# Early-fusion transformer block: all eight squares behind the third exponentials, sums of squares after the weighted values, first steps reordered

## Chip, cores and metric

One core of one Trainium2 chip runs the whole kernel. The metric is the device time of one execution in microseconds (us), the median over the runs given.

## What is computed

64 images of 224x224x3 are cut into 196 patches each and embedded to 256 channels; 32 text rows are appended, so each sequence has 228 rows. A causal attention block with 16 heads and an FFN with ternary weights follow, both with a residual.

```python
h = einsum('bnd,de->bne', patches, W_embed) + b_embed + pos_embed
h = concatenate([h, txt], axis=1)                      # 64 x 228 x 256
h = h + attn(layernorm(h), Wq, Wk, Wv, Wo, bo)         # 16 heads, causal
h = h + ffn(layernorm(h))                              # d_ff = 1024
# ffn: y = ternary_linear(x, w_up); h = gelu(y); out = ternary_linear(h, w_down)
# ternary_linear(x, w): (x / (sqrt(mean(x*x)) + 1e-8)) @ w_t.T,
#   w_t = sign(w) * (|w| > 0.5 * mean|w|)
```

## The kernel before

Two images are one pair; 32 pairs are worked through by a software pipeline of steps t = 0 to 32 and an ending. In step t the kernel embeds pair t (flag `A`), works on queries, keys, row maxima and values of pair t-1 (`Bm`), on exponentials and weighted values of pair t-2 (`Cc`), and on the output projection and FFN of pair t-3 (`Dd`). The 29 steps t = 3 to 31 have all four. Each step has six rounds k = 0 to 5. Each engine has its own instruction stream, a `step` function that issues its share of each round in an order written by hand. Nothing reorders it: every engine executes in program order and waits on semaphores.

What matters here of a step, for the FFN pair t-3:

- TensorE (PE): round 2 `up` (eight groups of four matmuls), round 3 `down` of block 0, round 4 `down` of block 1, and in round 4 `sum_squares`, eight matmuls that add up the squares over partitions. Round 4 ends with `to_columns(t, "xt", ...)`, the transposes of the normalized rows of the next pair (line 395, `dense<-ident,xn`). They write the PSUM bank that DVE's `final` has to have read.
- ScalarE (ACT): round 2 eight `gelu`, then a load of the exponential's table, the third exponential of the step, the mask seed for the next row scores (`seed`, line 718, `score<-above`), then other copies. `square(m)` (line 740) writes one of four buffers `sq[m % 4]`; from m = 4 on it waits until POOL has added the buffer's earlier content.
- GpSimd (POOL): `causal` masks each block of exponentials (line 1291); `accumulate(m)` (line 1310, `acc`) adds square m, seven per step; `low_sums` (line 1316, `accl`) follows the seventh; `square_roots` (line 1328, `ssq`) is a power of four numbers; `rstd` (line 1343) the same for the next pair's normalization.
- VectorE (DVE): `gelu_lo` (line 995, `gl`), maxima of the scores, moments (lines 1008 and 1012), `mean_squares` (line 1215), `final` (lines 1082 to 1094, with `h<-dense,ssq,h`), `pixels_lo` (line 971), `collect` (lines 981 and 984).

The chain that ties them: squares, `acc`, `accl`, `sum_squares` on PE, `mean_squares` on DVE, `square_roots` on POOL, `final` on DVE, `to_columns` on PE. In the row scores of round k+1 PE waits for the seeds of round k, which ACT (and in rounds 0 and 1 also DVE, line 1041) writes over the bank after the exponential has read it.

PE, ACT and DVE also run a start-up: the first pixels, weights and text are loaded by SyncE's queue, the weights split into high and low parts, and the ternary weights built from `tern` (lines 946 to 966) while steps 0 to 2 run.

Of the kernel before, what the change touches and what calls it, by code (L numbers as in the profile page):

```python
# [73 lines left out]
def build(nc, x, txt, w_embed, b_embed, pos, wqkvo, bo, w_upT, w_downT, out):  # L74
    with ExitStack() as ctx:
# [200 lines left out]
        def _(sp):  # L276
# [5 lines left out]

            load_pixels(0, 0)
# [3 lines left out]
            sp.dma_start(brow, b_embed).then_inc(s_row, 16)  # L287
            sp.dma_start(stage_a, wqkvo).then_inc(s_wa, 16)
# [26 lines left out]
            def step(t, hs):  # L315
                if live(t) and t + 1 < NPAIR:
                    load_pixels(t + 1, 0)
                    load_pixels(t + 1, 1)
                if live(t):

                    if isinstance(t, int) and t == 2:
                        sp.wait_ge(v["tern"], 2)
                        apart(sp)
                    if began(t - 4):
                        sp.wait_ge(s_out, count(32, t - 4, 32))
                        apart(sp)
                    if began(t - 1):
                        sp.wait_ge(s_txt, count(16, t - 1, 16))
                    sp.dma_start(h[RP1:R, hs, 2 * D:4 * D].rearrange("p (b d) -> p b d", b=2),
                                 txt[bass.ds(t * 2, 2)].rearrange("b r d -> r b d")).then_inc(s_txt, 16)  # L330
# [14 lines left out]
        def _(eng):  # L345
# [12 lines left out]
            def embed(pair, m, first, behind):  # L358

                if isinstance(pair, int) and pair == 0 and m == 0 and first == 0:  # L360
                    eng.wait_ge(v["we"], 1)
# [3 lines left out]
                for piece in range(first, behind):  # L365
                    ph, c = divmod(piece, C)
                    if c == 0 and m == 0:
                        eng.wait_ge(s_low[ph], count(1, pair, 1))
                    mov = [q[:, ph].rearrange("p (b c n) -> p b c n", b=2, c=C)[:, :, c] for q in pT]
                    stat = [w[:, 2 * c + ph, m * 128:m * 128 + 128] for w in we]  # L370
                    last = three(o, stat, mov, piece == 0, piece == 2 * C - 1)
                if behind == 2 * C:
                    last.then_inc(pe["emb"], 1)
# [205 lines left out]
            def step(t, hs):  # L579
                u = hs % 2  # L580
                A, Bm, Cc, Dd = live(t), live(t - 1), live(t - 2), live(t - 3)
                for k in range(ROUNDS):
# [32 lines left out]
                    if A and k == 1:  # L615
                        embed(t, 0, 2, 6)
# [63 lines left out]
        def _(eng):  # L680
# [47 lines left out]
            def exponential_table(pair):  # L728

                if began(pair - 1):  # L730
                    eng.wait_ge(a["warm"], pair)
                act(warm[:], shift[0:1], ACT.Exp).then_inc(a["warm"], 1)
# [60 lines left out]

            eng.wait_ge(p["w"], 9)
# [5 lines left out]
            def step(t, hs):  # L800
# [3 lines left out]
                for k in range(ROUNDS):  # L804
# [25 lines left out]
                    if Cc and k in (0, 3, 4):  # L830
                        unscaled(t - 2, k if k < 2 else k - 1)
# [15 lines left out]
                    if Cc and k == 1:  # L847
                        unscaled(t - 2, 1)
                    if A and k == 1:
                        hidden_columns(t, 0)  # L850
                    if A and k == 2:
                        hidden_columns(t, 1)
                    if Dd and k == 2:
                        square(t - 3, 4)
                        square(t - 3, 5)
                    if Cc and k == 3:
                        context_hi(t - 2, 0)
                    if following and k == 3:
                        pixels_hi(t + 1, 0)
                        pixels_hi(t + 1, 1)  # L860
                    if A and k == 5:
# [44 lines left out]
        def _(eng):  # L906
# [28 lines left out]
            def weights_rest():  # L935
                eng.wait_ge(s_row, 16 * 3)
                tt(posb[:], posb[:], brow.rearrange("p (o d) -> p o d", o=1).broadcast_to([R, 2, D]),
                   ALU.add).then_inc(v["w"], 1)
                eng.wait_ge(a["w"], 2)
# [19 lines left out]

            def ternary(i, done):  # L960
                up2, down2 = [z[:].rearrange("p a b -> p (a b)") for z in (wup, wdn)]
                src, dst, w = ((stage_u, up2, 0), (stage_d[0], down2[:, 0:1024], 1),
                               (stage_d[1], down2[:, 1024:2048], 1))[i]
                ts(dst, src, tern[:, 6 + w:7 + w], None, ALU.is_lt).then_inc(v["tbelow"], 1)
# [135 lines left out]
            def step(t, hs):  # L1100
                u = hs % 2
                A, Bm, Cc, Dd = live(t), live(t - 1), live(t - 2), live(t - 3)
                for k in range(ROUNDS):
# [15 lines left out]
                    if Bm:  # L1119
                        maxima_unit(t - 1, k)  # L1120
                    if k == 1:
                        seed(t, k)
                    if t == 0 and k == 2:
                        weights_rest()
# [8 lines left out]
                    if t == 1 and k == 4:  # L1133
                        ternary(1, 0)
                    if t == 2 and k == 2:
                        ternary(2, 2)
# [10 lines left out]
                    if t == 2 and k == 0:  # L1147
                        ternary(0, 1)
# [3 lines left out]
                    if Bm and k == 2:  # L1152
                        maxima_in_queries(t - 1, 1 - u, 0)
                    if A and k == 3:
# [4 lines left out]
                    if A and k == 3:  # L1159
                        eng.wait_ge(v["h"], count(2, t, 2))  # L1160
# [5 lines left out]
                        if began(t - 1):  # L1166
                            eng.wait_ge(p["rstd1"], count(1, t - 1, 1))
                        ts(ve1[:], mv1[:, :, 1:2].rearrange("p j o -> p (j o)"), EPS, None,
                           ALU.add).then_inc(v["ve1"], 1)
                    if Dd and k == 4:  # L1170
# [93 lines left out]
        def _(eng):  # L1264
# [158 lines left out]
```

## Time and profile before

| | us |
|---|---|
| median of 3 runs | 1891.5 |
| lowest and highest | 1889.1 and 1891.72 |
| profiled execution | 1891.8 |
| its span, first to last instruction | 1890.1 |
| PE busy | 1739.6 (92%) |
| DVE busy | 1469.8 (78%) |
| ACT busy | 1353.6 (72%) |
| POOL busy | 907.4 (48%) |

The profiled execution is 1.7 us longer than its span. Busy shares are averages over steps; a PE that is busy is not at its peak, since small matmuls overlap. What a step costs is read from the waits inside it.

### The profile page before, as it was taken

The page shows a single profiled execution, that of the slowest core. Times are in us where ns is not written, and L with a number is a line of the kernel's source. Part 1 is how long each engine was busy: PE and PEld are TensorE (multiplying, and loading weights), DVE is VectorE, ACT ScalarE, POOL GpSimd, SP SyncE. Part 2 cuts the span into 40 slices and gives each one's busy share as a digit, 9 for nine tenths or more (in the row PEclk, how much of TensorE's full clock was granted, in tenths as well). Part 3 has the DMA queues.
Part 4 walks back from the last instruction along what each step waited for, and adds up shares of the span by engine and source line. Part 5 has one row for each costly group of instructions (what it writes and reads, how often), then busy time and mean ns, then how long its engine had stood idle before and what let it go on. Part 6 is the DMA issues. An engine that isn't in the chain of part 4 may idle for free.

```text
span 1890.1 us, 49479 instructions
## 1 busy us (share of the span) xinstructions
PE 1739.6 (92%) x20178; PEld 1405.4 (74%) x20178; DVE 1469.8 (78%) x2625; ACT 1353.6 (72%) x1881; POOL 907.4 (48%) x713
## 2 busy tenths in 40 slices
PE   5779999999999999999999999999999999999876
PEld 5657777777777877777777777787777777777655
DVE  5667887887888787788788788878778878878745
ACT  3357777777777778777777777777877777777753
POOL 2224445555444555444555544455544455554434
PEclk8789999999999999999999999999999999999988
DMA  4010111111111111011111111111101111100000
GB/s 173 27 44 16 50 51 51 52 50 31 35 50 53 50 51 44 24 50 50 51 52 50 31 36 50 53 50 51 46 22 50 50 51 52 49 22 19 23 30 24
DMA packets 64921, 85.60 MB, mean 45 GB/s; under 512 B 14306, under 2 KB 55750, under 8 KB 64440
## 3 DMA queue, kind: packets, MB, share of 16 engines
q1 hardware_dynamic: 64696, 82.44, 14.0%
q8 instruction: 160, 2.62, 0.6%
q14 instruction: 65, 0.53, 0.1%
HBM read 45.03 MB, written 14.94 MB: 32 GB/s over the span
## 4 chain that ended last, share of the span: by engine, by line
PE 32%; DVE 20%; ACT 18%; POOL 15%; issue 13%; DMA 1%; SPq 1%; POOLq 0%; ACTq 0%; DVEq 0%
PE dense L347 17%; PE score L347 10%; POOL acc L1310 7%; ACT pr L711 6%; ACT sq L740 4%; POOL ssq L1328 4%; PE dense L395 3%; ACT g L726 3%; PE pvps L347 2%; DVE st L1008 2%; POOL accl L1316 2%; DVE h L1004 2%; DVE qm L1048 2%; DVE mx L1029 2%; ACT qm L748 2%
## 5 line engine op out<-in xcount | busy, mean ns | idle before, releaser
L1291 POOL TENSOR_SCALAR_AFFINE_SELECT pr<-pr 114x1368 f32<-114x1368 f32 x190 | 255.6, 1345 | 312.3 <-ACT pr L711 312.3
L711 ACT ACTIVATE pr<-score,shift 114x1824 f32<-114x1824 f32 x190 | 338.1, 1780 | 89.1 <-PE score L347 89.1
L1310 POOL TENSOR_TENSOR acc<-acc,sq 128x456 f32<-128x456 f32 x190 | 232.9, 1226 | 45.3 <-ACT sq L740 22.4
L347 PE MATMUL score<-km,qm 32*114 32x228 f32 (+1 forms) x4096 | 204.0, 324 | 50.6 <-ACT score L718 28.3
L995 DVE TENSOR_TENSOR gl<-g 128x456 f16<-128x456 f32 x256 | 227.7, 937 | 21.4 <-ACT g L726 20.9
L347 PEld LDWEIGHTS score<-km,qm 32*114 32x114 f32 x4096 | 158.4, 175 | 94.4 <-issue 45.2
L347 PE MATMUL dense<-wdn,g 128*114 128x256 bf16 x992 | 225.4, 276 | 1.5 <-DVE gl L995 1.3
L347 PE MATMUL dense<-wdn,gl 128*114 128x256 bf16 x992 | 221.6, 273 | 0.0
L347 PE MATMUL score<-qm,km 32*114 32x114 f32 (+1 forms) x4096 | 204.5, 325 | 16.7 <-DVE mx L1029 11.3
L347 PEld LDWEIGHTS score<-qm,km 32*114 32x114 f32 x4096 | 158.9, 175 | 56.6 <-issue 30.7
L347 PE MATMUL pvps<-pr,vp 114*32 114x228 f32 x4048 | 176.3, 315 | 25.1 <-POOL pr L1291 24.7
L786 ACT ACTIVATE cxraw<-pvps 128x456 f32<-128x456 f32 x128 | 70.5, 551 | 171.6 <-PE pvps L347 169.5
L718 ACT ACTIVATE score<-above 114x1368 f32<-114x1368 bf16 (+1 forms) x187 | 187.1, 1000 | 5.9
L1322 POOL TENSOR_TENSOR pw<-ve,exps 114x8 f32<-114x8 f32 x32 | 53.1, 1661 | 252.5 <-DVE ve L1197 252.5
L347 PEld LDWEIGHTS pvps<-pr,vp 114*32 114x32 f32 x4048 | 111.2, 110 | 82.2 <-POOL pr L1291 32.1
L347 PE MATMUL dense<-pT_hi,we_hi 128*128 128x392 f32 x384 | 138.9, 362 | 10.4 <-DVE we_lo L932 10.4
L1025 DVE TENSOR_REDUCE mx<-score 114x4 f32<-114x912 f32 x128 | 140.8, 1100 | 9.9 <-PE score L347 9.9
L347 PE MATMUL dense<-xT_hi,wup 128*128 128x456 f16 x512 | 141.8, 359 | 3.3 <-DVE xT_lo L975 3.3
L726 ACT ACTIVATE g<-dense 128x456 f32<-128x456 f32 x256 | 135.0, 553 | 9.7 <-PE dense L347 6.6
L347 PE MATMUL dense<-xT_lo,wup 128*128 128x456 f16 x512 | 141.2, 358 | 0.0
L740 ACT ACTIVATE sq<-g 128x456 f32<-128x456 f32 x256 | 138.8, 579 | 3.2 <-POOL acc L1310 3.2
L748 ACT ACTIVATE qm<-dense,pmask 128x456 f32<-128x456 f32 x128 | 74.4, 632 | 92.8 <-PE dense L347 92.8
(147 smaller groups left out, 4317.2 us busy)
## 6 DMA issues: line engine op xcount, KB each, us to landing
xin<-x SPq DMA_DIRECT2D x64, 588.0 KB, 4.5
cxraw<-cxraw SPq DMA_DIRECT2D x512, 28.5 KB, 1.8
out<-h SPq DMA_DIRECT2D x64, 228.0 KB
rs<-cxraw SPq DMA_DIRECT2D x256, 28.5 KB, 1.8
h<-txt SPq DMA_DIRECT2D x32, 64.0 KB, 3.1
km<-wqkvo SPq DMA_DIRECT2D x1, 1024.0 KB, 10.9
h<-w_upT SPq DMA_DIRECT2D x1, 1024.0 KB, 11.6
km<-w_embed SPq DMA_DIRECT2D x1, 768.0 KB, 5.3
```

The lines of the kernel that those rows point to most:

```text
L347: return nc.tensor.matmul(*args, **kw)
L711: act(probs(pair, q), score[0:R, :, 0:4 * R], ACT.Exp, bias=shift[:, 0:1], scale=float(HD) ** -0.5).then_inc(a["exp"], 1)
L718: act(*seed_of(t, k, SEEDS["act"][k]), ACT.Copy).then_inc(a["seed"], 1)
L726: act(g[:, m], bank_of("up", m)[:, 0:T2], ACT.Gelu).then_inc(a["gelu"], 1)
L740: act(sq[:, m % 4], g[:, m], ACT.Square).then_inc(a["sq"], 1)
L748: act(qm[:, par, u, m], bank_of("qk", 2 * m)[:, 0:T2], ACT.Copy, scale=pmask[:, par:par + 1]).then_inc(a["q"], 1)
L786: act(raw[:, k % 2].rearrange("p y s -> p (y s)"), pvps[:, 0:T2], ACT.Copy).then_inc(a["raw"], 1)
L995: tt(gl[:, m], g[:, m], hi_view(g[:, m]), ALU.subtract).then_inc(v["gl"], 1)
L1025: nc.vector.tensor_reduce(mx[:, 1, 1, 32 - 16 * third:128:32], score[0:R, :, 0:2 * R], AX.X, ALU.max)
L1291: nc.gpsimd.affine_select(out=blocks, in_=blocks, compare_op=ALU.is_ge, fill=0.0, base=0, pattern=[[0, 4], [0, n], [1, R]], channel_multip ...
L1310: tt(acc[:], sq[:, 0] if m == 1 else acc[:], sq[:, m % 4], ALU.add).then_inc(p["acc"], 1)
L1328: tt(ssq[:, 1], ssq[:, 0], exps[:, 1], ALU.pow).then_inc(p["ss"], 1)
```

## The change

Four streams get another order within the steady step:

1. ACT: none of the squares stands between the gelus. All eight stand behind the third exponential and its seed: two, a copy of hidden columns, four, and two at the head of round 3. `unscaled(t-2, 1)` moves ahead of the second exponential, and the pixel copies ahead of `context_hi` in round 3.
2. POOL: no accumulation ahead of the third mask; six behind it, the seventh and `low_sums` behind the mask of round 3, behind `rstd`.
3. PE: `sum_squares` moves behind the weighted values of round 4. One piece of `embed` (three matmuls) moves from round 1 to round 0.
4. DVE: `collect(0)` moves behind the moments; in round 4 `context_lo`, `mean_squares` and `final` come ahead of `pixels_lo`.

In the first steps the activation table is loaded by a one-element copy before the pixels arrive, the text of pair 0 is requested ahead of the attention weights, the first embedding starts with high-by-high products, and splitting the attention weights and building the ternary weights move to other places of DVE's stream. The code of the ending is unchanged.

```diff
@@ SyncE
+            load_text(0, 0)
             sp.dma_start(stage_a, wqkvo).then_inc(s_wa, 16)
...
@@ TensorE
+                if pair == 0 and m == 0:
+                    ph = first // C
+                    eng.wait_ge(a["w"], 1)
+                    eng.wait_ge(a["pix"], ph + 1)
+                    for piece in range(first, behind):
+                        mm(o, stat(0, piece), mov(0, piece), start=(piece == 0), stop=False)
+                    eng.wait_ge(s_low[ph], 1)
...
                     if Dd and k == 4:
-                        sum_squares(t - 3)
                         down(t - 3, 1, 0)
                     if A and k == 5:
                         queries_keys(t, 0)
                     weighted_values(*values_of(t, k))
+                    if Dd and k == 4:
+                        sum_squares(t - 3)
                     scores_columns(*columns_of(t, k), score_emptied(t, k, True))
...
-                        embed(t, 0, 0, 2)
+                        embed(t, 0, 0, 3)
...
-                        embed(t, 0, 2, 6)
+                        embed(t, 0, 3, 6)
@@ ScalarE
+            eng.wait_ge(v["w"], 1)
+            act(warm[:], shift[0:1], ACT.Copy).then_inc(a["warm"], 1)
...
                         for m in range(8):
                             gelu(t - 3, m)
-                            if 3 <= m < 7:
-                                square(t - 3, m - 3)
                         exponential_table(t - 3)
...
-                    if Cc and k in (0, 3, 4):
+                    if Cc and k in (0, 1, 3, 4):
                         unscaled(t - 2, k if k < 2 else k - 1)
...
-                    if Cc and k == 1:
-                        unscaled(t - 2, 1)
                     if A and k == 1:
                         hidden_columns(t, 0)
+                    if Dd and k == 2:
+                        square(t - 3, 0)
+                        square(t - 3, 1)
                     if A and k == 2:
                         hidden_columns(t, 1)
                     if Dd and k == 2:
-                        square(t - 3, 4)
-                        square(t - 3, 5)
-                    if Cc and k == 3:
-                        context_hi(t - 2, 0)
+                        for m in range(2, 6):
+                            square(t - 3, m)
@@ VectorE
-                    if Bm:
+                    if t == 0 and k == 5:
+                        absolute_sum(0)
+                        absolute_sum(1)
+                    if Bm and not (t == 1 and k == 4):
                         maxima_unit(t - 1, k)
+                    if t == 1 and k == 5:
+                        ternary_below(0)
...
                     if t == 0 and k == 4:
-                        absolute_sum(0)
-                        absolute_sum(1)
+                        attention_weights()
...
-                    if Cc and k == 3:
-                        collect(t - 2, 0)
                     if A and k == 3:
...
+                    if Cc and k == 3:
+                        collect(t - 2, 0)
+                    if Cc and k == 4:
+                        context_lo(t - 2, 0)
                     if Dd and k == 4:
                         mean_squares(t - 3)
-                    if Cc and k == 4:
-                        context_lo(t - 2, 0)
+                        final(t - 3, (hs + 1) % 4, 0)
                     if A and t + 1 < NPAIR and k == 4:
                         pixels_lo(t + 1, 0)
-                    if Dd and k == 4:
-                        final(t - 3, (hs + 1) % 4, 0)
...
+                    if t == 1 and k == 5:
+                        ternary(0, 1)
@@ GpSimd
-                    if Dd and k == 2:
-                        accumulate(t - 3, 1)
-                        accumulate(t - 3, 2)
-                        accumulate(t - 3, 3)
...
                     if Dd and k == 2:
-                        for m in range(4, 8):
+                        for m in range(1, 7):
                             accumulate(t - 3, m)
+                    if Dd and k == 3:
+                        accumulate(t - 3, 7)
                         low_sums(t - 3)
```

POOL's stream in rounds 2 to 4 of a steady step, before (`pr` are the exponentials that `causal` masks):

```order
L1291 AFFINE_SELECT pr<-pr 114x8x114
L1310 TENSOR_TENSOR acc<-acc,sq 128x456 x4
L1316 TENSOR_TENSOR accl<-acc 128x456
L1343 TENSOR_TENSOR rstd<-ve,exps 114x4
L1291 AFFINE_SELECT pr<-pr 114x4x342
L1328 TENSOR_TENSOR ssq<-ssq,exps 114x4
```

The same stretch after the change (the lines of the changed file are some 40 higher):

```order
L1330 AFFINE_SELECT pr<-pr 114x8x114
L1349 TENSOR_TENSOR acc<-sq 128x456
L1349 TENSOR_TENSOR acc<-acc,sq 128x456 x5
L1378 TENSOR_TENSOR rstd<-ve,exps 114x4
L1330 AFFINE_SELECT pr<-pr 114x4x342
L1349 TENSOR_TENSOR acc<-acc,sq 128x456
L1355 TENSOR_TENSOR accl<-acc 128x456
L1367 TENSOR_TENSOR ssq<-ssq,exps 114x4
```

Before, three accumulations stood ahead of this stretch; now all seven lie in it, and `accl` has moved behind `rstd` and the next mask.

PE's stream in round 4, before, from the last part of `sum_squares` (`onesb`) on:

```order
L347 MATMUL dense<-onesb,accl 114x1
L347 MATMUL dense<-wdn,g 114x256
L347 MATMUL dense<-wdn,gl 114x256
L347 MATMUL pvps<-pr,vp 32x228 x4
L347 MATMUL pvps<-pr,vp 32x114 x4
L347 MATMUL score<-qm,km 114x114 x4
```

After the change, from the last of `down`'s first part on:

```order
L351 MATMUL dense<-wdn,gl 114x256
L351 MATMUL pvps<-pr,vp 32x228 x4
L351 MATMUL pvps<-pr,vp 32x114 x4
L351 MATMUL pvps<-pr,vp 32x228 x4
L351 MATMUL pvps<-pr,vp 32x114 x4
L351 MATMUL dense<-onesb,acc 114x1
L351 MATMUL dense<-onesb,accl 114x1
```

The matmul that needs `accl` now stands between the weighted values and the column scores of round 4; the parts of `down` and the transposes `xt` are queued behind it.

ACT's stream around the third exponential, before:

```order
L726 ACTIVATE g<-dense 128x456
L740 ACTIVATE sq<-g 128x456
L726 ACTIVATE g<-dense 128x456
L732 ACT_TABLE_LOAD
L732 ACTIVATE warm<-shift 1x1
L711 ACTIVATE pr<-score,shift 114x1824
L718 ACTIVATE score<-above 114x4x228
L792 ACTIVATE hT<-dense 128x392
L740 ACTIVATE sq<-g 128x456 x4
L786 ACTIVATE cxraw<-pvps 128x456
```

After:

```order
L750 ACTIVATE g<-dense 128x456 x8
L755 ACT_TABLE_LOAD
L755 ACTIVATE warm<-shift 1x1
L735 ACTIVATE pr<-score,shift 114x1824
L742 ACTIVATE score<-above 114x4x228
L763 ACTIVATE sq<-g 128x456 x2
L815 ACTIVATE hT<-dense 128x392
L763 ACTIVATE sq<-g 128x456 x6
L809 ACTIVATE cxraw<-pvps 128x456
```

The first square has moved from between the gelus to behind the seed, and eight squares instead of four stand ahead of the copy `cxraw` of round 3.

## Rows read from the trace of the kernel before

**Rows 1.** Head of the page.

```profile
span 1890.1 us, 49479 instructions
```

**Rows 2.** PE in order of time, one step: start us, us, instruction, idle before and releaser.

```profile
821.68 1.05 PE L347 MATMUL score<-km,qm 32*114 32x228 f32 x24 [0.56 <-DVE score L1041]
...
829.77 1.05 PE L347 MATMUL score<-km,qm 32*114 32x228 f32 x24
...
836.55 0.55 PE L347 MATMUL dense<-xT_lo,wup 128*128 128x456 f16 x2
...
842.46 1.04 PE L347 MATMUL score<-km,qm 32*114 32x228 f32 x16 [0.56 <-ACT score L718]
...
851.35 0.22 PE L347 MATMUL dense<-onesb,acc 128*114 128x1 bf16 x1
...
851.80 0.30 PE L347 MATMUL dense<-wdn,g 128*114 128x256 bf16 x1
...
853.61 1.37 PE L347 MATMUL pvps<-pr,vp 114*32 114x228 f32 x32 [0.75 <-POOL pr L1291]
854.96 1.05 PE L347 MATMUL score<-qm,km 32*114 32x114 f32 x24
...
858.50 0.27 PE L347 MATMUL dense<-wdn,gl 128*114 128x256 bf16 x1
859.13 0.97 PE L395 MATMUL dense<-ident,xn 114*128 114x114 f32 x8 [0.36 <-DVE h L1094]
```

**Rows 3.** ACT in order of time, the same step.

```profile
837.69 0.57 ACT L726 ACTIVATE g<-dense 128x456 f32<-128x456 f32 x1
...
839.67 1.76 ACT L711 ACTIVATE pr<-score,shift 114x1824 f32<-114x1824 f32 x1
841.47 0.93 ACT L718 ACTIVATE score<-above 114x912 f32<-114x912 bf16 x1
```

**Rows 4.** POOL in order of time, the same step.

```profile
843.37 5.07 POOL L1310 TENSOR_TENSOR acc<-acc,sq 128x456 f32<-128x456 f32 x4 [0.76 <-ACT sq L740]
848.52 1.31 POOL L1316 TENSOR_TENSOR accl<-acc 128x456 f16<-128x456 f32 x1
851.15 1.02 POOL L1343 TENSOR_TENSOR rstd<-ve,exps 114x4 f32<-114x4 f32 x1 [1.32 <-DVE ve L1168]
852.14 1.42 POOL L1291 TENSOR_SCALAR_AFFINE_SELECT pr<-pr 114x1368 f32<-114x1368 f32 x1
854.96 2.62 POOL L1328 TENSOR_TENSOR ssq<-ssq,exps 114x4 f32<-114x4 f32 x1 [1.41 <-DVE ssq L1215]
```

**Rows 5.** DVE in order of time, the same step.

```profile
828.68 0.87 DVE L1041 CAST score<-above 114x684 f32<-114x684 bf16 x1 [3.13 <-ACT pr L711]
...
846.80 1.56 DVE L981 RECIPROCAL rs<-rs 128x228 f32<-128x228 f32 x1
```

**Rows 6.** POOL in step 31, which prepares no further pixels.

```profile
1748.68 1.32 POOL L1328 TENSOR_TENSOR ssq<-ssq,exps 114x4 f32<-114x4 f32 x1 [1.41 <-DVE ssq L1215]
```

**Rows 7.** ACT in the ending, eight squares of pair 30 in a row.

```profile
1848.93 1.99 ACT L740 ACTIVATE sq<-g 128x456 f32<-128x456 f32 x4
...
1854.15 0.58 ACT L740 ACTIVATE sq<-g 128x456 f32<-128x456 f32 x1 [0.71 <-POOL acc L1310]
```

**Rows 8.** First steps in order of time, DVE, PE and POOL.

```profile
18.95 2.29 DVE L940 TENSOR_TENSOR wa_lo<-km,wa_hi 128x2048 fp32r<-128x2048 f32 x1 [2.84 <-ACT wa_hi L807]
...
23.50 1.40 DVE L1008 BATCH_NORM_STATS2 st<-h 114x6 f32<-114x256 f32 x4 [1.01 <-DMA h<-txt]
...
98.92 1.05 PE L347 MATMUL score<-qm,km 32*114 32x114 f32 x24 [2.21 <-DVE mx L1029]
...
122.45 1.02 POOL L1343 TENSOR_TENSOR rstd<-ve,exps 114x4 f32<-114x4 f32 x1 [10.32 <-DVE ve L1168]
```

**Rows 9.** Chain of work of the first steps: start us, us, what.

```profile
27.44 3.32 DVE tern L946 x2
```

**Rows 10.** Stretches: us, busy us (instructions) per engine, granted clock, DMA share, GB/s.

```profile
803.30:859.10 55.80, 53.49 (x628) 43.22 (x629) 45.14 (x82) 42.35 (x60) 28.64 (x23) 1.00 0.15 45
```

More of the change, by code:

```diff
@@ L281, in load_pixels, with load_text @@
                 sp.dma_start(xin[:, ph], x[pair, :, ph]).then_inc(s_pix[ph], 16)
+            def load_text(t, hs):
+                sp.dma_start(h[RP1:R, hs, 2 * D:4 * D].rearrange("p (b d) -> p b d", b=2),
+                             txt[bass.ds(t * 2, 2)].rearrange("b r d -> r b d")).then_inc(s_txt, 16)
             load_pixels(0, 0)
@@ L326, in step @@
                         apart(sp)
[L327 removed]
+                    if t > 0:
                         sp.wait_ge(s_txt, count(16, t - 1, 16))
[L329 to L330 removed]
+                        load_text(t, hs)
                 if live(t - 2):
@@ L358, in embed @@
             def embed(pair, m, first, behind):
-                if isinstance(pair, int) and pair == 0 and m == 0 and first == 0:
-                    eng.wait_ge(v["we"], 1)
                 if first == 0:
@@ L364, in embed, with mov, stat @@
                 o = bank_of("emb", m)[:, 0:TP].rearrange("p (b n) -> p b n", b=2)
-                for piece in range(first, behind):
+                def mov(i, piece):
                     ph, c = divmod(piece, C)
[L367 to L371, printed above, removed]
+                    return pT[i][:, ph].rearrange("p (b c n) -> p b c n", b=2, c=C)[:, :, c]
+                def stat(i, piece):
+                    ph, c = divmod(piece, C)
+                    return we[i][:, 2 * c + ph, m * 128:m * 128 + 128]
+                if pair == 0 and m == 0:
[5 more added lines that the diff above has]
+                    eng.wait_ge(s_low[ph], 1)
+                    for piece in range(first, behind):
+                        mm(o, stat(0, piece), mov(1, piece), start=False, stop=False)
+                    eng.wait_ge(v["we"], 1)
+                    for piece in range(first, behind):
+                        last = mm(o, stat(1, piece), mov(0, piece), start=False, stop=(piece == 2 * C - 1))
+                else:
+                    for piece in range(first, behind):
+                        if piece % C == 0 and m == 0:
+                            eng.wait_ge(s_low[piece // C], count(1, pair, 1))
+                        last = three(o, [stat(i, piece) for i in range(2)], [mov(i, piece) for i in range(2)],
+                                     piece == 0, piece == 2 * C - 1)
                 if behind == 2 * C:
@@ L728, in exponential_table @@
             def exponential_table(pair):
-                if began(pair - 1):
-                    eng.wait_ge(a["warm"], pair)
+                eng.wait_ge(a["warm"], count(1, pair, 1))
                 act(warm[:], shift[0:1], ACT.Exp).then_inc(a["warm"], 1)
@@ L860, in step @@
                         pixels_hi(t + 1, 1)
+                    if Cc and k == 3:
+                        context_hi(t - 2, 0)
                     if A and k == 5:
@@ L938, in weights_rest, with attention_weights @@
                    ALU.add).then_inc(v["w"], 1)
+            def attention_weights():
                 eng.wait_ge(a["w"], 2)
@@ L958, in ternary_bounds, with ternary_parts, ternary_below @@
                 eng.wait_ge(v["tbound"], 4)
+            def ternary_parts(i):
+                up2, down2 = [z[:].rearrange("p a b -> p (a b)") for z in (wup, wdn)]
+                return ((stage_u, up2, 0), (stage_d[0], down2[:, 0:1024], 1),
+                        (stage_d[1], down2[:, 1024:2048], 1))[i]
+            def ternary_below(i):
+                src, dst, w = ternary_parts(i)
+                ts(dst, src, tern[:, 6 + w:7 + w], None, ALU.is_lt).then_inc(v["tbelow"], 1)
             def ternary(i, done):
[L961 to L964, printed above, removed]
+                src, dst, w = ternary_parts(i)
                 eng.wait_ge(v["tbelow"], done + 1)
@@ L1133, in step @@
                     if t == 1 and k == 4:
+                        ternary_below(1)
                         ternary(1, 0)
-                    if t == 2 and k == 2:
-                        ternary(2, 2)
                     if Cc and k == 0:
@@ L1146, in step @@
                         pixels_lo(t, 1)
-                    if t == 2 and k == 0:
-                        ternary(0, 1)
                     if Dd and k == 2:
@@ L1153, in step @@
                         maxima_in_queries(t - 1, 1 - u, 0)
+                    if t == 2 and k == 2:
+                        ternary_below(2)
+                        ternary(2, 2)
                     if A and k == 3:
@@ L1156, in step @@
                         hidden(t, hs, 1)
-                    if Cc and k == 3:
-                        collect(t - 2, 0)
                     if A and k == 3:
+                        if t == 1:
+                            maxima_unit(t - 1, 4)
                         eng.wait_ge(v["h"], count(2, t, 2))
```

5 lines of the change are left out of this document (3 added, 2 removed).

## The prediction

> **What bounds the kernel now.** The head of the page gives a span of 1890.1 us [rows 1]; the profiled execution took 1891.8, 1.7 more, and the median of the three runs is 1891.5, so the sums below are made on 1891.8 and hold for the median within 0.3. The steps have one length, and the stretch of one of them is 55.80 us with PE busy for 53.49 at a granted clock of 1.00, which is 2.4 GHz [rows 10]. So PE is nearly full, and what a reordering can win or lose in a step is what PE waits. Next I read PE in order of time [rows 2]. It waits at four places: row scores of round 1 at 821.68 (0.56, for DVE's seed), row scores of round 3 at 842.46 (0.56, for ACT's seed), weighted values of round 4 at 853.61 (0.75, for POOL's mask) and transposes `xt` at 859.13 (0.36, for DVE's `final`). Together 2.2 us of a step. Last I read who stands behind each wait.
>
> - At 842.46 it is ACT: last gelu at 837.69, table load, exponential 839.67, seed 841.47 to 842.40 [rows 3].
> - At 853.61 it is POOL: `rstd` at 851.15, behind a wait for DVE, then the mask from 852.14 to 853.56 [rows 4].
> - At 859.13 it is `ssq` on POOL, 854.96 to 857.58, with DVE's `final` behind it [rows 4]. The sums for it were in no hurry: `accl` was done at 849.83 [rows 4] and PE used it at 851.35 [rows 2].
>
> **The change, part by part.** I follow the step of the rows; all its times up to round 2 stay as they are.
>
> *The piece of embedding.* Its three matmuls move into round 0, where PE has 0.56 to spare [rows 2]: nothing as long as they fit. In round 2 PE then comes sooner to its row scores, but these wait for DVE's seed, which ends at 828.68 + 0.87 = 829.55 [rows 5], and they started at 829.77 [rows 2]. The gain is between 0 and 0.2; I take 0, since the exponential ahead of that seed now has a copy in front of it.
>
> *No squares between the gelus.* The last gelu then waits for PE alone. The last matmuls of `up` run from 836.55 to 837.10 [rows 2], so it starts at 837.15 instead of 837.69 [rows 3]. The table load, the exponential and the seed follow 0.55 sooner, the seed ends at 841.85, and the row scores of round 3 start at 841.9. The wait of 0.56 is gone. This is the good side.
>
> *All squares behind the seed.* Four squares take 1.99, 0.5 each [rows 7]. The first starts at about 841.8, the second ends at about 842.85, and POOL can start the first addition at 842.9. Additions follow each other by (848.52 - 843.37) / 4 = 1.29 [rows 4]. Before, three of the seven were done under the gelus, where POOL had nothing else, and only four stood here. Now six do: 842.9 + 6 x 1.29 = 850.65. `rstd` comes then, not at 851.15: its input is ready, since `collect`, at least the 1.56 of its reciprocal [rows 5], now stands behind the moments. One `rstd` later (0.99, [rows 4]) the mask runs from 851.65 to 853.07, and the weighted values start at 853.1, 0.5 sooner than at 853.61. Up to here the step has won half a microsecond, and the bound of this wait is POOL's seven-deep queue.
>
> *The seventh addition and `accl`.* They stand behind that mask: 853.1 + 1.29 = 854.4, plus 1.31 for `accl` [rows 4] is 855.7. PE is through with the weighted values 1.35 after their start (853.61 to 854.96, [rows 2]), at 854.45. The next instruction in its stream is `sum_squares`, which needs `accl`. PE stands for 1.3 us, a wait that the kernel before has not. The eight matmuls take 0.45 (851.35 to 851.80), then column scores and three parts of `down` take 3.65 (854.96 to 858.61) [rows 2]: 855.75 + 0.45 + 3.65 = 859.85, and `xt` starts at 859.9 instead of 859.13. Queued behind the wait are the column scores, the exponential that reads them, `down` and `xt`, and with `xt` the queries and keys of the next pair; none is hidden.
>
> *`final` ahead of `pixels_lo`.* `ssq` took 2.62 with DVE subtracting beside it [rows 4]. In step 31, which has no such subtraction, the same instruction took 1.32 [rows 6]. So the old wait at `xt` goes away: sums at 856.2, `ssq` done by 857.8, `final` one microsecond later, before PE comes at 859.9. If `ssq` were to stay at 2.62, `final` would end at about 860.2 and cost 0.3 more. The Trainium skill (GPSIMD Engine Reference, 8. Key points) says that GpSimd shares its SBUF interfaces with VectorE and that instructions with two SBUF inputs contend; by that rule `ssq` shortens as in step 31, and the seventh addition and `accl`, now beside DVE's `context_lo`, may instead lengthen.
>
> *Sum of a step.* -0.55 at the seed, nothing of it kept at the mask beyond 0.5, then +1.3 of new wait, 0 for `sum_squares` (moved, not added), -0.36 and a rounding of the old `xt` wait: 859.9 - 859.13 = +0.75. Bounds: if one of the two squares ahead of the first addition ran under the seed, everything behind it came 0.5 sooner, giving +0.25; a `ssq` of 2.62 gives +0.3 more, +1.05. I take 0.75, since every price is that of the same instruction in the same surroundings. It is paid in each of 29 steps (3 to 31): 21.8. Step 31 had no such old wait and pays 0.3 more, step 32 has neither `rstd` nor pixels and pays some 0.3. Together +22.4.
>
> *ACT in round 3.* Eight squares in a row take, in the ending, from 1848.93 to 1854.73, 5.8 us instead of 4, because from the fifth on each waits for additions [rows 7]. Here they end at about 847.6, so the exponential of round 3 starts near 847.9 and its seed ends near 851. PE waits about 1 us for it ahead of the row scores of round 4. That lies under the wait for the mask at 853.1 with 0.3 to spare, so it costs nothing; without that cover it would.
>
> *First steps.* In step 0 DVE's moments started at 23.50 after 1.01 of waiting for the text, and the 2.29 of `wa_lo` stood ahead of the hidden rows [rows 8]. With the text early and `wa_lo` later that is 3.3, provided the first embedding is as much earlier, for which the table load and the high parts are taken out of its path. Behind the moments 3.32 of absolute sums [rows 9] are exchanged for the 2.29 of `wa_lo`: 1.0. In step 2 PE waited 2.21 for maxima that stood behind the ternary weights [rows 8]; these move into DVE's idle time: 2.2. Also in step 2 `rstd` at 122.45 waited for DVE [rows 8]; `collect` no longer stands ahead: at least 1.56 [rows 5], I take 1.9. Sum 8.4; bounds 4.5 (only the last two and half of the first) and 13 (half as much again, if the waits behind these in steps 0 to 2 shrink too).
>
> **Total.** 1891.8 + 22.4 - 8.4 = 1905.8, say 1906. With +0.25 and 13: 1891.8 + 7.3 + 0.6 - 13 = 1886.7. With +1.05 and 4.5: 1918.4.
>
> **The rivals.** *Slower, as above* (0.58): 1906, own range 1895 to 1918.
>
> *Faster: `accl` is there when PE comes* (0.20). If POOL's queue is 1.3 us shorter than I work out, PE runs from 853.1 through 1.35 + 0.45 + 3.65 to `xt` at 858.6, and the step is 0.5 shorter: 1891.8 - 15 - 8.4 = 1868. Half of that already decides: with `accl` at 855.2 a step costs only 0.25 and first steps and steady steps cancel. For it: ten POOL instructions are priced from four neighbours, and these lie partly beside other DVE work than before. Against it: nothing in the new order starts the first addition sooner. A partial case gives 1878 to 1888.
>
> *No difference* (0.12): the new wait is some 0.5 shorter and eats what the first steps give: 1892.
>
> *ACT is the bound* (0.06). If the exponential of round 3 is later than 847.9 by more than the 0.3 to spare, POOL, PE and the next exponential slide together: 0.3 more per step, 1915.
>
> *PE's clock falls* (0.04). The new waits of 1 and 1.3 us are longer than any in the steady step, where the clock stood at 1.00 [rows 10]. If 3 us of each step ran at 1.2 GHz, they would hold 1.5 less work: 29 x 1.5 more, 1950. The Trainium skill (TensorE: Matmul & The Clock Gate, Part 1) has the clock throttled by default and released by activity; against it, the rest of each step is dense.
>
> **How the numbers follow.** The forecast is the likeliest case, 1906. The range of 8 in 10 is 1880 to 1918: it leaves out the clock, the end of the ACT case and most of the full faster case. 0.2%, 3.8 us, is about what this measurement tells from no change. Slower 0.68 (the first case, ACT and clock), same 0.12, faster 0.20.
>
> **What would show it.** Right: last gelu of a step 0.5 sooner and the wait of row scores on ACT's seed in round 3 gone; a new wait of PE of about 1.3 us at `dense<-onesb,acc` (or its weight load) for POOL's `accl`; `ssq` at 1.0 to 1.4 us; no wait of `xt` for DVE; a step of 56.5 us instead of 55.8; `rstd` of step 0 some 3.3 us sooner. Wrong: `sum_squares` without a wait, additions at a pitch below 1.2, or a step under 55.8 us.

## The result and the profile after

The changed kernel takes 1941.91 us, the median of 4 runs (1940.71 to 1946.31), beside 1891.61 for the kernel before on the same chip (1889.1 to 1892.29): ratio 1.0273, 95% interval [1.0254, 1.0291]. It is slower, as forecast, but by 50 us and not by 14, and outside the range that I gave. The profiled execution took 1946.31.

The head of its page, to be read beside [rows 1]:

```profile
span 1944.6 us, 49481 instructions
...
PE 1784.9 (92%) x20178; PEld 1452.9 (75%) x20178; DVE 1431.2 (74%) x2625; ACT 1367.4 (70%) x1882; POOL 869.1 (45%) x713
```

The span is 54.5 us longer, and PE is busy for 45 us more with the same number of instructions. Work that nobody added can only be work that ran slower. So after the head the first view is the stretches with their granted clock, which answer to [rows 10]. Columns: stretch, its length, busy us (instructions) of PE, PE's weight loads, DVE, ACT and POOL, granted clock, DMA share, GB/s. First two whole steps, an early and a late one, then three short pieces of the late one:

```profile
181.27:237.75 56.48, 53.56 (x640) 43.42 (x636) 43.76 (x81) 42.84 (x59) 27.48 (x23) 1.00 0.15 45
...
814.70:872.74 58.04, 55.20 (x640) 45.07 (x636) 43.83 (x81) 42.80 (x59) 27.40 (x23) 0.97 0.14 44
```

```profile
869.90:873.30 3.40, 2.08 (x53) 1.68 (x44) 1.22 (x3) 2.19 (x5) 2.34 (x3) 1.00 0.00 0
873.30:876.70 3.40, 3.40 (x24) 3.33 (x17) 2.51 (x5) 3.10 (x2) 1.65 (x2) 0.51 0.18 56
876.70:880.10 3.40, 3.40 (x44) 3.06 (x43) 2.06 (x5) 0.99 (x2) 3.40 (x5) 0.99 0.29 84
```

A step of 55.80 became 56.48 at full clock and 58.04 with a piece at 1.2 GHz in it: from 873.30 to 876.70 PE has no idle time at all, and gets 24 instructions done, where the next stretch of that length has 44. The granted clock falls like this once in every steady step from 409 us on, and before that once, at 238.4. The kernel before has no such stretch between 136 and 1791 us.

Then PE in order of time, which answers to [rows 2]:

```profile
846.03 1.05 PE L351 MATMUL score<-km,qm 32*114 32x228 f32 x24 [0.40 <-DVE score L1073]
...
859.59 1.06 PE L407 MATMUL dense<-ident,hT 128*114 128x128 f32 x8 [0.41 <-ACT hT L815]
...
867.09 1.05 PE L351 MATMUL score<-km,qm 32*114 32x228 f32 x24 [0.53 <-ACT score L742]
...
869.21 1.37 PE L351 MATMUL pvps<-pr,vp 114*32 114x228 f32 x32
...
871.90 0.19 PE L351 MATMUL dense<-onesb,acc 128*114 128x1 bf16 x1 [1.32 <-POOL accl L1355]
...
877.68 0.95 PE L418 MATMUL dense<-ident,xn 114*128 114x114 f32 x8
```

PE stops for 1.32 us at the sums of squares, right ahead of the slow stretch. The waits for the seed ahead of round 3's row scores, for the mask at `pvps` and for DVE's `h` at the transposes `xt` are gone. The wait of 0.56 for DVE's seed has moved from round 1 to round 2 and is 0.40 there. Two are new, for ACT's `hT` and for the seed of round 4. POOL in the same step, for [rows 4]:

```profile
859.14 1.15 POOL L1349 TENSOR_TENSOR acc<-sq 128x456 f32<-128x456 f32 x1 [0.85 <-ACT sq L763]
860.44 6.35 POOL L1349 TENSOR_TENSOR acc<-acc,sq 128x456 f32<-128x456 f32 x5
866.75 1.02 POOL L1378 TENSOR_TENSOR rstd<-ve,exps 114x4 f32<-114x4 f32 x1
867.74 1.42 POOL L1330 TENSOR_SCALAR_AFFINE_SELECT pr<-pr 114x1368 f32<-114x1368 f32 x1
869.12 1.18 POOL L1349 TENSOR_TENSOR acc<-acc,sq 128x456 f32<-128x456 f32 x1
870.38 1.38 POOL L1355 TENSOR_TENSOR accl<-acc 128x456 f16<-128x456 f32 x1
872.74 1.03 POOL L1367 TENSOR_TENSOR ssq<-ssq,exps 114x4 f32<-114x4 f32 x1 [0.98 <-DVE ssq L1254]
```

Six additions from 859.14 to 866.75 are 1.27 apiece, then `rstd`, the mask, the seventh addition and `accl` until 871.76: the queue that the forecast wrote down, in its order. `ssq` takes 1.03 instead of 2.62. ACT, for [rows 3] and [rows 7]:

```profile
853.39 0.55 ACT L750 ACTIVATE g<-dense 128x456 f32<-128x456 f32 x1 [0.22 <-PE dense L351]
...
857.15 0.94 ACT L742 ACTIVATE score<-above 114x912 f32<-114x912 bf16 x1
858.02 1.04 ACT L763 ACTIVATE sq<-g 128x456 f32<-128x456 f32 x2
...
863.00 0.58 ACT L763 ACTIVATE sq<-g 128x456 f32<-128x456 f32 x1 [0.71 <-POOL acc L1349]
```

The seed starts 3.76 behind the last gelu, where it was 3.78 [rows 3], and now the gelu waits for PE alone.

In the first steps the moments of step 0 start at 19.89 instead of 23.50, against [rows 8]. In step 2 the row scores that stood at 132.50 stand at 127.42. The wait of 2.21 for maxima at 98.92 is gone: the same column scores start at 96.24 without one. One of 0.59 is new ahead of the column scores of round 4:

```profile
96.24 1.05 PE L351 MATMUL score<-qm,km 32*114 32x114 f32 x24
...
123.06 1.05 PE L351 MATMUL score<-qm,km 32*114 32x114 f32 x24 [0.59 <-DVE mx L1061]
127.42 1.05 PE L351 MATMUL score<-km,qm 32*114 32x228 f32 x24 [2.37 <-ACT score L742]
```

**The sum of the two traces.** From one `ssq` to the next, over the 28 full intervals, after is 56.5 us longer; the time up to the first `ssq` is 3.4 shorter and the rest 1.4 longer: 54.5. Steps at full clock are 56.38 to 56.48 instead of 55.81, 28 x 0.57 = 16; the other 40 come with the low clock, 24 intervals of 58.0 or more (1.64 each) and one of 57.62, whose own stop at `accl` is only 0.72. My theory after this reading: the move of the squares makes the wait, and the wait makes the clock fall. The rival: the clock falls for a reason of its own (the sum of all idle time near there, or something in the first steps), and the wait is beside it.

### The profile page after: what moved, and what is told of

Read it like the earlier page. It is cut to its first block, busy times and chain, and to the rows that moved or that the text cites. A ratio compares the mean times of both kernels' runs of the same rounds, so it can differ in the third digit from the quotient of the medians.

```text
span 1944.6 us, 49481 instructions
## 1 busy us (share of the span) xinstructions
PE 1784.9 (92%) x20178; PEld 1452.9 (75%) x20178; DVE 1431.2 (74%) x2625; ACT 1367.4 (70%) x1882; POOL 869.1 (45%) x713
## 3 DMA queue, kind: packets, MB, share of 16 engines
q8 instruction: 160, 2.62, 0.6%
## 4 chain that ended last, share of the span: by engine, by line
PE 31%; issue 23%; ACT 19%; POOL 19%; DVE 5%; DMA 1%; SPq 1%; POOLq 0%; ACTq 0%; DVEq 0%
PE dense L351 22%; POOL acc L1349 10%; ACT pr L735 9%; PE score L351 7%; POOL pr L1330 4%; ACT xn L789 3%; ACT sq L763 3%; POOL pw L1361 3%; POOL accl L1355 2%; DVE score L1073 1%; ACT L755 1%; PE dense L418 1%; DMA xin<-x 1%; DVE nb L1109 1%; ACT g L750 1%
## 5 line engine op out<-in xcount | busy, mean ns | idle before, releaser
L1330 POOL TENSOR_SCALAR_AFFINE_SELECT pr<-pr 114x1368 f32<-114x1368 f32 x190 | 276.9, 1458 | 632.6 <-ACT pr L735 632.6
L351 PE MATMUL dense<-wdn,g 128*114 128x256 bf16 x992 | 263.6, 305 | 1.5 <-DVE gl L1027 1.3
L351 PE MATMUL dense<-wdn,gl 128*114 128x256 bf16 x992 | 257.1, 299 | 0.0
L1349 POOL TENSOR_TENSOR acc<-acc,sq 128x456 f32<-128x456 f32 x190 | 220.9, 1163 | 22.8
L1027 DVE TENSOR_TENSOR gl<-g 128x456 f16<-128x456 f32 x256 | 156.0, 640 | 19.8 <-ACT g L750 5.7
L351 PEld LDWEIGHTS dense<-wdn,g 128*114 128x114 bf16 x992 | 147.8, 149 | 13.2 <-issue 2.6
L1055 DVE TENSOR_REDUCE mx<-score 114x4 f32<-114x912 f32 x64 | 70.8, 1106 | 112.3 <-PE score L351 112.3
L1057 DVE TENSOR_REDUCE mx<-score 114x4 f32<-114x912 f32 x128 | 140.8, 1100 | 14.2 <-PE score L351 14.1
L351 PEld LDWEIGHTS dense<-wdn,gl 128*114 128x114 f16 x992 | 146.6, 148 | 0.0
```

The lines of the kernel that those rows point to most:

```text
L351: return nc.tensor.matmul(*args, **kw)
L1027: tt(gl[:, m], g[:, m], hi_view(g[:, m]), ALU.subtract).then_inc(v["gl"], 1)
L1055: nc.vector.tensor_reduce(mx[:, 0, 1, 16:128:32], two(0), AX.XY, ALU.max)
L1057: nc.vector.tensor_reduce(mx[:, 1, 1, 32 - 16 * third:128:32], score[0:R, :, 0:2 * R], AX.X, ALU.max)
L1330: nc.gpsimd.affine_select(out=blocks, in_=blocks, compare_op=ALU.is_ge, fill=0.0, base=0, pattern=[[0, 4], [0, n], [1, R]], channel_multip ...
L1349: tt(acc[:], sq[:, 0] if m == 1 else acc[:], sq[:, m % 4], ALU.add).then_inc(p["acc"], 1)
```

## The experiments

Ratios are to the kernel before, on the same chip. A fill is a run of matmuls on data that lies there anyway, with a result that nothing reads.

**1. The wait filled.** In `sum_squares`, behind the wait for the freed bank and ahead of the one for `accl`:

```
+                if pair < P:
+                    for n in range(12):
+                        mm(ps[0:R, 256:512], hi_view(g[:, n % NFF, 0:R]), wdn[:, n % NFF], start=True, stop=True)
```

> The changed kernel with twelve more matmuls (128x114 by 128x256, results unused) on PE between the weighted values of round 4 and the wait for accl, which fill the 1.32 us that PE stands there. They add work and remove none. Theory C (clock): the new wait of PE makes the granted clock fall to 1.2 GHz behind it in most steps, and that is what makes a step 58.0 us instead of 56.4. Filled, the clock stays at 1.00 and a step is 56.4 us throughout: 24 steps by 1.6 us less, about 1901 us. Theory P (path): the time is lost on POOL's path and behind it, whatever the clock does: steps stay at 58.0 us, about 1942 us.

Measured 1901.3 us (1897.24 to 1905.07), ratio 1.0063 [1.0046, 1.008]. One step:

```profile
800.00:856.35 56.35, 54.80 (x642) 44.68 (x641) 43.75 (x82) 42.82 (x60) 27.47 (x22) 1.00 0.15 45
```

PE has more to do than in the changed kernel and the kernel is 41 us faster. The clock stays at 1.00 in every steady step. So the clock costs some 40 us. 56.35 is also the step that the change leaves when the clock stays up: 0.55 more than before.

**2. Sums of squares behind round 4's column scores.** PE meets `accl` 1.05 us later:

```
+                    scores_columns(*columns_of(t, k), score_emptied(t, k, True))
                     (sum_squares stands here)
-                    scores_columns(*columns_of(t, k), score_emptied(t, k, True))
```

> The changed kernel with sum_squares on PE behind the column scores of round 4 instead of ahead of them; nothing else moves. PE then reaches it 1.0 us later and waits about 0.35 us for accl instead of 1.32. Theory C: no fall of the clock in the steady steps, and the step is shorter by the wait covered (0.98 us) until final holds xt (0.2 us): about 55.6 us, 29 steps, total about 1881 us. Theory P: the path accl, sums, mean squares, ssq, final, xt sets the step, so the gain is small (under 0.3 us a step): about 1935 us or more.

Measured 1901.74 us (1897.59 to 1905.01), ratio 1.0064 [1.0049, 1.008]. Steps are 56.40 at full clock. The clock was as expected, the 1881 was a miss. What PE waited for between 400 and 1500 us (in total, times, longest):

```profile
PE dense L351 <- DVE aT_lo L1007: 14.1, 20, 0.7
...
PE dense L351 <- POOL accl L1355: 5.8, 20, 0.3
```

One microsecond less at `accl`, and 0.7 that was not there before at `aT_lo`, which stands on DVE behind `final`, which hangs on the sums of squares. By this reading the sums must be both late enough for POOL and early enough for DVE.

**3. The first steps alone**, on the kernel before: table loaded and text requested early, `wa_lo`, ternary weights and absolute sums moved, the first embedding in three pieces at step 0 only.

> The kernel before with the changes of the first steps alone (table load, text, first embedding, attention and ternary weights); all steady orders as before. The prediction's sum was -8.4 us: 1883 us. The trace of the changed kernel has the row scores of round 5 in step 2 at 127.42 instead of 132.50, 5.1 us sooner, but part of that is collect behind the moments, which this kernel leaves out (at least 1.6 us): by it 1886 to 1889 us.

Measured 1886.91 us (1883.36 to 1888.67, 12 runs), ratio 0.9982 [0.9973, 0.9991]. The first `ssq` comes at 177.29 instead of 184.71, 7.4 sooner. The profiled span is only 4.9 shorter: the intervals of the ending are 55.92 and 70.83, where they were 54.81 and 69.79, with 27 us instead of 20 at 1.2 GHz behind 1780 us, the last stretch of each left out. The steps between stay at 55.82.

**4. Four squares back between the gelus**, and POOL's additions 1 to 3 back ahead of round 3's mask; all the rest of the change stays.

```
                         for m in range(8):
                             gelu(t - 3, m)
+                            if 3 <= m < 7:
+                                square(t - 3, m - 3)
```

> The changed kernel with ACT's squares 0 to 3 back between the gelus, and POOL's accumulations 1 to 3 back ahead of the third mask, 4 to 7 and accl behind it; the other orders of PE, DVE and ACT and the first steps stay changed. accl is then done some 4 us before PE comes to it, rstd need not wait for the moments, and the mask of round 4 comes 1.2 us sooner. Theory S (the squares alone cost the time, by the wait for accl and the clock behind it): no wait at sum_squares, clock 1.00, a step of about 54.6 us, total about 1850 us, faster than before. Rival R (some of the loss comes with the other orders: sum_squares behind the weighted values, final ahead of pixels_lo, collect later): step not below 55.8 us, 1887 us or more.

Measured 1873.75 us (1872.89 to 1874.03), ratio 0.9916 [0.9904, 0.9929]. Steps are 55.41, clock 1.00. Faster than both kernels, though not by what I expected, since PE now has another wait, ahead of the column scores:

```profile
PE score L351 <- DVE mx L1060: 16.6, 19, 0.9
```

So of the whole change it is the move of the squares and their additions that costs: from 55.41 to 56.38 at full clock, 0.97 a step, and 1.6 more through the clock. The rest of it, taken together, is a gain, from 55.81 to 55.41 a step; no run takes that rest apart.

**5. Half of the wait filled**, 6 matmuls at the place of experiment 1.

> The changed kernel with 6 unused matmuls of 256 columns (their result goes to columns that nothing reads) between the freeing of sum_squares' bank and its wait for accl, for the 29 steps that have one. With 12 of them the whole wait of 1.32 us was filled and the clock stayed up (1901.3 us). Six should take some 0.66 us and leave a wait of about 0.66. Theory C1, the single long stop of PE at accl is what lowers the clock, and one about as long as the others of the step (0.5 to 0.7) doesn't: steps of 56.4, about 1902 us, mean granted clock .980. Theory C2, it takes hardly any stop at that place: half of it is still enough, steps of 58.0, 1.2 GHz for 3.4 us in each of them, about 1942.

Measured 1900.74 us (1898.7 to 1902.12), ratio 1.0052 [1.0038, 1.0066], steps of 56.33, clock 1.00:

```profile
846.52 1.05 PE L351 MATMUL score<-km,qm 32*114 32x228 f32 x24 [0.55 <-ACT score L745]
...
851.23 0.22 PE L351 MATMUL dense<-onesb,acc 128*114 128x1 bf16 x1 [0.43 <-POOL accl L1358]
```

**6. The same 6 matmuls 4 us earlier**, ahead of round 4's row scores, where PE waited 0.53.

> The changed kernel with the same 6 unused matmuls ahead of round 4's row scores, where PE waited 0.53 us for ACT's seed; the wait of 1.32 us at accl is left (or shortened a little by what the rows come later: at most 0.2). Theory C1, the single long stop decides: the clock still falls in the steps, 58.0 each, about 1942 us, clock .957. Rival, it is the idle time of that neighbourhood together (0.53 and 1.32 and 0.41 us in some 12 us) that decides: with 0.5 of it filled the clock stays up, 56.4 a step, about 1902.

Measured 1942.7 us (1941.64 to 1943.41), ratio 1.0274 [1.026, 1.0288], steps of 58.02:

```profile
867.69 0.19 PE L351 MATMUL dense<-onesb,acc 128*114 128x1 bf16 x1 [1.32 <-POOL accl L1359]
```

```profile
868.80:872.20 3.40, 3.40 (x29) 3.17 (x22) 2.48 (x5) 2.54 (x2) 1.37 (x2) 0.50 0.13 41
```

The same work at another place buys nothing. Experiments 5 and 6 differ only in where six matmuls stand, and lie 42 us apart. That speaks for the one stop and against the sum of idle time around it.

**7. A wait put in.** The kernel of experiment 4, and ahead of `sum_squares`, where PE did not stop, one for DVE's `context_lo`:

```
+                    if Dd and Cc and k == 4:
+                        eng.wait_ge(v["ct"], count(2, t - 2, 1))
```

> The faster kernel of the last runs (squares back between the gelus, 1873.8 us, steps of 55.41, no low clock in them) with one wait more for PE ahead of sum_squares: DVE's context_lo of this step, which ends after accl. PE should stand there for 1 to 2 us where it stood not at all. If a wait of that length at that place is enough to lower the clock whatever the rest of the change does: 3.4 us at 1.2 GHz in each step and steps near 58, about 1950 us. If the stop costs only itself, steps of 56.4 and about 1903. If the wait is taken out of the next one (column scores, 0.87 now), steps stay under 56 and about 1880.

Measured 1953.38 us (1950.59 to 1956.31), ratio 1.0332 [1.0314, 1.0349]. Steps of 58.0, all of them, from the first:

```profile
875.05 0.22 PE L351 MATMUL dense<-onesb,acc 128*114 128x1 bf16 x1 [1.82 <-DVE ct_lo L1022]
```

```profile
876.90:880.30 3.40, 3.40 (x18) 3.40 (x17) 2.51 (x5) 2.94 (x2) 1.64 (x2) 0.51 0.20 61
```

One wait, which adds no work, costs 80 us. A stop of PE at that place is enough to lower the clock, without squares or POOL's queue having moved.

**8. Two squares between the gelus**, first addition ahead of the third mask, `sum_squares` behind the column scores.

> The changed kernel with squares 0 and 1 back between the gelus (behind gelus 3 and 4, where PE paces ACT), the first addition ahead of the third mask, 2 to 6 behind it, the last with accl behind round 3's mask, and sum_squares behind round 4's column scores. accl would end near 1 us earlier against PE than in the changed kernel, and PE meets it later, so no stop at accl and no low clock. If the path from accl over DVE's final and aT_lo sets the step: 56.4 less 1.0 to 1.5, 54.9 to 55.4 a step, 1857 to 1874 us. If PE's wait for the column scores' maxima (0.87 with four squares back) sets it: 55.4, about 1874, no better than four squares back. If the squares' place and not their number costs: near 56.4, 1902.

Measured 1897.63 us (1896.46 to 1897.97), ratio 1.0035 [1.0023, 1.0048], steps of 56.28, nearest to the third of the expectations:

```profile
851.85 1.05 PE L351 MATMUL score<-qm,km 32*114 32x114 f32 x24 [1.28 <-DVE mx L1062]
...
859.00 0.47 PE L351 MATMUL dense<-aT_hi,wa_hi 128*128 128x456 f32 x1 [0.78 <-DVE aT_lo L1008]
```

The maxima were late behind DVE's scaling of the context. And here PE stopped for 1.27 to 1.31 us in each steady step, and the clock stayed at 1.00 in all of them but one.

**9. The maxima sooner**, on the kernel of experiment 4. On DVE the scaling of the context stands behind round 4's maxima instead of ahead of them; the splitting of it is moved into round 5 on ACT and DVE.

```
                 nc.vector.reciprocal(rs[:, b], rs[:, b]).then_inc(v["rs"], 1)
...
-                    if Cc and k == 4:
-                        context_lo(t - 2, 0)
+                    if Cc and k == 4:
+                        scaled(t - 2, 0)
```

> The kernel with four squares back between the gelus (1873.8 us, steps of 55.41) in which PE's longest stop is 0.87 us ahead of round 4's column scores, for maxima that end 1.1 us late because DVE first multiplies the context by the reciprocals (1.45 us beside a mask of POOL, 0.63 elsewhere). Here the multiplication stands behind these maxima, and ACT's and DVE's splitting of the context behind them in round 5. Row scores end at 837.0 in that trace and the maxima began at 838.4, so they can begin 1.3 sooner. If that stop is what bounds the step: 0.87 less in each of 29, steps of 54.5 to 54.7, 1849 to 1855 us. If the path over DVE's final and aT_lo bounds it, as it did where sum_squares stood behind the columns: it begins with PE's sum of squares, which stays where it was, so steps of 55.4 and 1874 us. If the split context is late for the output projection instead: 55.6 to 56.

Measured **1855.01 us** (1854.72 to 1856.57), ratio **0.9815** [0.9802, 0.9829]. One step:

```profile
800.00:854.79 54.79, 53.51 (x636) 43.45 (x632) 46.09 (x81) 42.24 (x59) 27.26 (x23) 1.00 0.15 46
```

The wait of 0.87 is gone from the list, and 0.62 of it is gained, a little less than the first of the expectations. This is the fastest version.

**10. The same move on the kernel of experiment 8.**

> The same move of the multiplication in the kernel with two squares between the gelus (1897.6 us, steps of 56.28), where PE stopped for 1.28 us ahead of the column scores and then 0.78 for aT_lo. There the sum of squares stands behind the columns, so it comes sooner with them: if the stop for the maxima sets the step, 1.2 less, steps of 55.1 and about 1863 us. If it goes into a wait for accl or aT_lo instead, 56.0 to 56.3 and about 1895. The clock stays up in either case.

Measured 1892.38 us (1889.73 to 1894.96), ratio 1.0017 [1.0008, 1.0026], steps of 56.17. The wait for the maxima went, and the step kept 0.11 of it:

```profile
PE dense L351 <- DVE aT_lo L1009: 15.6, 20, 0.8
PE dense L351 <- DVE km L1109: 14.7, 20, 0.8
```

Experiments 2, 8 and 10 have the sums behind the column scores, all three stand 0.7 to 0.8 for `aT_lo`, and all lie between 56.2 and 56.4, with none or two of the squares between the gelus. That order of PE looks like a bound of its own. It is not shown: the order was not tried with four squares between the gelus, and DVE's `pT_lo` also stands ahead of `aT_lo`.

## Why the prediction was wrong

The sign and the mechanism of the step were right, the time was not. Its steps in turn:

- **The piece of embedding**: taken as 0, between 0 and 0.2. No run tried it alone. In the trace it fills the wait of 0.56 in round 1, and 0.40 of waiting for the next seed stands ahead of round 2's row scores instead, as the forecast describes.
- **Last gelu sooner, seed's wait gone**: right; the wait ahead of round 3's row scores is not in the trace.
- **Additions, mask, weighted values**: pitch 1.27 against 1.29. The trace shows no wait at `pvps`, where the forecast's own sum left some 0.3. The wait of 0.41 for `hT`, which now stands behind two squares on ACT, was not foreseen; it lies ahead of the stop at `accl`.
- **A new wait of 1.3 at `accl`**: measured 1.32.
- **`final` ahead of `pixels_lo`**: `ssq` 1.03 where I took 1.3, no wait at `xt`: right. The row of [rows 6] was the nearest and still a little slow. The contention between GpSimd and VectorE that the forecast cites there from the Trainium skill (GPSIMD Engine Reference, 8. Key points) agrees with the trace: `ssq` without DVE's subtraction beside it is the shorter one.
- **Step of +0.75**: 0.57 at full clock, 0.55 in experiment 1. The term was 0.2 too large, some 5 us in all, and inside its bounds. Counted from the step's first `xt` (803.31 before, 819.66 after), `accl` is ready after 52.1 us, where the forecast has 52.4.
- **ACT in round 3**: the last square ends at 863.58, and PE waits 0.53 for the seed of round 4. I had expected 1 us; hidden either way.
- **First steps, -8.4**: mis-sized. Experiment 3 measures 7.4 sooner at the first `ssq`, but 4.9 in the span and 2.1 between the medians (3.4 by the ratio, 1.7 to 5.1), since the ending gives some of it back. In the changed kernel itself the row scores of step 2 come 5.1 sooner, and the first `ssq` only 3.4. There PE also ran at a granted clock of 0.50 from 84.9 to 91.7 us, where the traces of the kernel before and of experiments 1 and 3 show 1.00; experiment 1, with the same start-up, has its first `ssq` 7.6 sooner. The lower bound of 4.5 was nearer to the time gained in the end, though the parts that it names (2.2, 1.9 and half of 3.3) add up to 5.75.
- **The clock**: this is the step that failed. With the wait filled the kernel takes 1901.3 us, 5 from the forecast and inside its own range; the 40.6 above that are the clock, which the forecast's sum holds at nothing. I had the case among the rivals, with its place, "3 us of each step" at 1.2 GHz, 1.5 us lost in each and 1950 us as its time. Measured are 3.4 us, 1.64 and 1942. What was wrong is its chance, 0.04, and the reason for it, "the rest of each step is dense". PE was busy for 53.56 of 56.48 in a step with this stop at full clock, and it did not keep the clock up: experiment 6 makes the rest denser still and changes nothing, experiment 5 shortens the one stop and brings back the 41 us. The argument that spoke for the rival, a new wait longer than any in the steady step, was the one to price.

Behind these rows stands the Trainium skill (TensorE: Matmul & The Clock Gate, Part 1, HAM oscillation): a wait that comes back with every tile of a loop can throttle TensorE anew each time, and the penalty is half of the throttled time. The trace agrees with both: the fall comes back with every step, and 3.40 us at a granted clock of 0.51 cost 1.64, where half would be 1.70. The page's own case has waits for DMA that outlast the matmuls between them. Here a stop of 1.32 us in a step of 56 is enough.

**What stays open.** What exactly about a stop lowers the clock. In the changed kernel itself these two waits are equal:

```profile
350.91 0.19 PE L351 MATMUL dense<-onesb,acc 128*114 128x1 bf16 x1 [1.32 <-POOL accl L1355]
...
407.29 0.19 PE L351 MATMUL dense<-onesb,acc 128*114 128x1 bf16 x1 [1.32 <-POOL accl L1355]
```

The first is followed by a step at full clock, the second by 3.4 us at 1.2 GHz from 409.1 on. Of the 28 stops of 1.32 at `accl` in this trace 26 are followed by the slow stretch; those at 180.44 and 350.91 are not. Stops of 0.43 and 0.87 never lowered it in a steady step, 1.82 always did, about 1.28 at another place (experiment 8) did so in one of 29 steady steps, at 1303.7. So length matters, and is not all of it. The fills also put work where the stop was, so experiments 1 and 5 do not tell a shorter stop from more work at that place.

## What to carry to other kernels

Price a new stop of TensorE in a dense loop twice: once by its length, and once by half of the slow stretch that may follow it in every step, here 1.6 us beside a stop of 1.3. A stop a little over a microsecond, at one place, was enough; many short ones were not, so it can pay to fill half of it, as experiment 5 did. And when work is moved off the front of a queue, write down the whole queue of the engine behind it (here POOL's ten instructions): that sum held within 0.3 us. The way out here was to put four squares back between the gelus (1873.75 us), and then to reorder DVE so that PE's longest remaining wait went (1855.01 us).

## What the runs showed of the hardware

- The granted clock fell to one of its two levels, 1.2 GHz, for 3.4 us after most stops of 1.32 us and all of 1.82 us at one place in a loop that kept PE over 90% busy, and came back by itself while PE worked on.
- An instruction of DVE with two operands in SBUF and one of POOL that run side by side take longer than alone, one or both of them. The same multiplication `cxraw` of DVE takes 0.63 us alone and 1.45 beside a mask of POOL; the subtraction `ct_lo` takes 0.62 and, in experiment 10, beside POOL's `pT_lo`, 2.23:

```profile
840.46 0.62 DVE L1020 TENSOR_TENSOR ct_lo<-cxraw,ct_hi 128x456 fp32r<-128x456 f32 x1
```

```profile
857.18 2.23 DVE L1027 TENSOR_TENSOR ct_lo<-cxraw,ct_hi 128x456 fp32r<-128x456 f32 x1
```

The first row is of experiment 4, the second of experiment 10. `ssq` on 114 x 4 numbers took 2.62 [rows 4] beside DVE's `pT_lo` and 1.03 without it, so small instructions pay as well.
